# State sum of a selective scan: sixteen state products added by TensorE alone instead of by GpSimd and TensorE

**Profile.** One profiled execution on the slowest core, in us unless ns is written; L12 is line 12 of the kernel. 1 busy time (PEld: TensorE's weight loads), 2 busy tenths in 40 slices (PEclk: granted clock), 3 DMA queues, 4 the chain that ended last, 5 costly groups with the idle time before them and its releaser, 6 DMA issues.

```text
span 929.6 us, 17593 instructions
## 1 busy us (share of the span) xinstructions
PE 824.4 (89%) x6296; PEld 545.6 (59%) x6296; DVE 629.8 (68%) x1078; ACT 455.3 (49%) x982; POOL 493.0 (53%) x475
## 2 busy tenths in 40 slices
PE   4056768778899999999999999999999999999996
PEld 1033444444445777777777777776776776855442
DVE  5967887888433766666666766766766756866666
ACT  4643555553334665465455555554554554623222
POOL 2956687775141564454454454553644544636881
PEclk8579898988899999999999999999999999999998
DMA  7500040000203002002002001010020020022311
GB/s 265 243 1 1 1 157 25 1 1 1 91 1 136 1 2 92 1 2 91 0 0 90 0 7 83 0 63 27 0 90 0 0 91 1 2 92 68 114 45 45
DMA packets 10008, 44.82 MB, mean 48 GB/s; under 512 B 2848, under 2 KB 2912, under 8 KB 6000
## 3 DMA queue, kind: packets, MB, share of 16 engines
q1 hardware_dynamic: 8016, 44.11, 12.6%
q10 hardware_dynamic: 1952, 0.19, 0.2%
HBM read 43.18 MB, written 1.11 MB: 48 GB/s over the span
## 4 chain that ended last, share of the span: by engine, by line
PE 75%; DVE 13%; issue 6%; POOL 4%; ACT 2%; DMA 1%; SPq 0%; DVEq 0%; POOLq 0%; ACTq 0%
PE PO L1188 13%; PE PTT L1169 9%; PE PG L1119 8%; PE PS L1289 8%; PE PG L1141 8%; PE PS L1155 8%; PE PO L1002 5%; DVE PS L745 4%; PE PS L1158 4%; PE PG L1002 4%; PE PG L1129 3%; PE PS L1002 2%; POOL RB L310 1%; PE PS L1141 1%; DVE mx L861 1%
## 5 line engine op out<-in xcount | busy, mean ns | idle before, releaser
L393 POOL TENSOR_SCALAR RB<-RB,rl 128x768 f32<-128x768 f32 x128 | 116.3, 908 | 209.8 <-DVE rl L854 209.8
L601 ACT ACTIVATE RA<-PTT 128x768 f16<-128x768 f32 x126 | 102.2, 811 | 155.3 <-PE PTT L1169 155.1
L607 ACT ACTIVATE RB<-PS,negb,cq 128x768 f32<-128x768 f32 x128 | 126.7, 990 | 39.8 <-DVE negb L866 39.2
L839 DVE TENSOR_TENSOR RA<-PTT,RA 128x512 f16<-128x512 f32 (+1 forms) x256 | 130.1, 549 | 19.4 <-ACT RA L601 17.8
L861 DVE TENSOR_REDUCE mx<-PS 128x1 f32<-128x768 f32 x128 | 121.6, 950 | 25.5 <-PE PS L1158 25.0
L328 POOL TENSOR_TENSOR RB<-RB 128x512 f16<-128x512 f32 x96 | 113.9, 1186 | 8.0
L1169 PE MATMUL PTT<-ident,RB 128*128 128x128 f32 x768 | 105.1, 273 | 3.5 <-DVE RA L839 3.5
L1188 PE MATMUL PO<-RA,RB 128*128 128x128 f16 x768 | 105.5, 219 | 0.0
L1155 PE MATMUL PS<-kTc_hi,RA 128*128 (+1 forms) x256 | 96.9, 379 | 0.0
L1188 PE MATMUL PO<-RA,Vc_hi 128*128 128x128 f16 x1024 | 92.3, 219 | 1.2 <-DVE RA L844 1.2
L1169 PEld LDWEIGHTS PTT<-ident,RB 128*128 128x128 f32 x768 | 87.3, 141 | 7.6 <-issue 3.7
(11 more groups left out here) (181 smaller groups left out, 1433.2 us busy)
## 6 DMA issues: line engine op xcount, KB each, us to landing
RB<-wa SPq DMA_DIRECT2D x12, 1024.0 KB, 6.4
RB<-wb SPq DMA_DIRECT2D x12, 1024.0 KB, 4.8
RB<-scratch SPq DMA_DIRECT2D x16, 512.0 KB, 5.2
kTc_hi<-pieces SPq DMA_DIRECT2D x2, 1024.0 KB, 6.0
kTc_lo<-pieces SPq DMA_DIRECT2D x2, 1024.0 KB, 12.1
RA<-be SPq DMA_DIRECT2D x1, 2048.0 KB, 8.5
RB<-xT SPq DMA_DIRECT2D x4, 256.0 KB, 4.0
Vc_hi<-pieces SPq DMA_DIRECT2D x1, 1024.0 KB, 17.7
```

The lines of the kernel that those rows point to most:

```text
L393: pool.tensor_scalar(Pb[(s - 1) % 4], Pb[(s - 1) % 4], rl[:, k:k + 1], 1.0, ALU.mult, ALU.mult)\
L607: act.activation(Pb[s % 4], PS[s % 2][:, 0:KL], ACT.Exp, scale=cq[:, h, t:t + 1], bias=negb[:, s:s + 1], accum_out=lsum[:, s:s + 1]).then_ ...
L839: dve.tensor_tensor(pt[s % 2][1][:, k0:k1, :], PTT[:, k0 * P:k1 * P].rearrange("p (k n) -> p k n", n=P), pt[s % 2][0][:, k0:k1, :], ALU.su ...
```

**Timings so far.**

| quantity | value |
|---|---|
| median of 3 runs | 930.94 us (930.41 to 931.47) |
| profiled execution, its own time | 931.39 us |
| its span in the profile | 929.6 us |
| busy: TensorE, VectorE, ScalarE, GpSimd | 824.4, 629.8, 455.3, 493.0 us |
| GpSimd pair adds and chunk products (128x1024) | mean 2.37 and 2.39 us |
| granted TensorE clock in 120 to 150 and 150 to 180 us | 0.89 and 0.94 of full speed |

**Computes.**

```python
def _L0_attn_ref(x, A_log, D, x_proj_w, dt_proj_w, dt_proj_b):
    A = -jnp.exp(A_log)
    xp = jnp.einsum('bld,rd->blr', x, x_proj_w)
    ...
    dt = jax.nn.softplus(jnp.einsum('blr,dr->bld', dt_in, dt_proj_w) + dt_proj_b)
    dA = jnp.exp(dt[..., None] * A)
    dBx = dt[..., None] * B[:, :, None, :] * x[..., None]
    def step(h, inp):
        dA_t, dBx_t, C_t = inp
        h = dA_t * h + dBx_t
        y = jnp.einsum('bdn,bn->bd', h, C_t)
        return (h, y)
    ...
    y = jnp.moveaxis(ys, 0, 1) + D * x
    return y
...
x = _layernorm(x + _L0_attn_ref(...), axis=-1)
x = _layernorm(x + _L0_xattn_ref(x, ctx_4096, ...), axis=-1)
```

**Modification.** GpSimd's pair adds are dropped. TensorE sums all sixteen state products itself, eight for each pair, as soon as VectorE has written them; GpSimd's next dBx in each chunk waits for TensorE's sum of that pair instead of for its own add.

```diff
@@ -176,7 +176,7 @@
...
-            "zc_ready", "y_ev", "xd_ready", "u_ready", "dA_ready", "dBx_ready", "h_ready", "g_ready", "pair_added_v", "pair_added_p", "y_mm",
+            "zc_ready", "y_ev", "xd_ready", "u_ready", "dA_ready", "dBx_ready", "h_ready", "g_ready", "y_mm",
...
@@ -302,18 +302,11 @@
             def dBx(j, c):
 
                 pool.wait_ge(bb_ld[c], 16 * (j // HC + 1))
-                if j and c % 2:
+                if j:
                     pool.wait_ge(S["y_mm"], 2 * (j - 1) + c // 2 + 3)
-                elif j:
-                    pool.wait_ge(S["pair_added_p"], 2 * (j - 1) + c // 2 + 1)
                 ub = u_s.unsqueeze(1).broadcast_to([P, NPC, SX])
                 pool.tensor_tensor(W[c].rearrange("p (n t) -> p n t", n=NPC), Bb[:, c * NPC:(c + 1) * NPC, :],
                                    ub, ALU.mult).then_inc(S["dBx_ready"], 1)
-
-            def pair_add(j, pair):
-
-                pool.wait_ge(S["g_ready"], NCH * j + 2 * pair + 2)
-                pool.tensor_tensor(W[2 * pair + 1], W[2 * pair + 1], W[2 * pair], ALU.add).then_inc(S["pair_added_p"], 1)
 
             def w_piece(s, i, c, free=None):
 
@@ -348,7 +341,6 @@
             dBx(0, 3)
             for j in range(STEPS):
                 last = j == STEPS - 1
-                pair_add(j, 0)
                 if j == 0:
                     split(3)
                 if j == 6:
@@ -361,7 +353,6 @@
                 rk_of(j)
                 if not last:
                     dBx(j + 1, 1)
-                pair_add(j, 1)
                 if not last:
                     dBx(j + 1, 2)
                     dBx(j + 1, 3)
@@ -1013,14 +1004,14 @@
                 if pair == 0:
                     pe.wait_ge(S["xd_ready"], j + 1)
                     pe.wait_ge(S["r_ev"], j + 1)
-                pe.wait_ge(S["pair_added_p"], 2 * j + pair + 1)
+                pe.wait_ge(S["g_ready"], NCH * j + 2 * pair + 2)
                 for t in range(2):
                     if pair == 0:
                         pe.matmul(yp[0][:, t, :], xd[:, t * P:(t + 1) * P], ident[:, :], start=True, stop=False)
-                    for n in range(NPC):
-                        at = n * SX + t * P
-                        last = pe.matmul(yp[pair][:, t, :], W[2 * pair + 1][:, at:at + P], ident[:, :],
-                                         start=(pair == 1 and n == 0), stop=(n == NPC - 1))
+                    for m in range(2 * NPC):
+                        at = m % NPC * SX + t * P
+                        last = pe.matmul(yp[pair][:, t, :], W[2 * pair + m // NPC][:, at:at + P], ident[:, :],
+                                         start=(pair == 1 and m == 0), stop=(m == 2 * NPC - 1))
                 last.then_inc(S["y_mm"], 1)
 
             pe.sem_inc(S["v_lo"], 2)
```

**Forecast.** No engine was full; a scan step of 22.96 us was set by a loop through k norm, transposes, V products and scans. Losing 5.6 us in 6.5 steps, about 36 us, gave 967 us, range 950 to 979.

**After the run.** The changed kernel takes 949.65 us (median of 4 runs, 947.38 to 950.18) against 931.21 us (930.41 to 933.42) of the kernel before on the same chip: 18.4 us slower. Its profiled execution, the fastest of the four, took 947.38 us, with a span of 945.6 us against 929.6 us.

The account below looks back on a forecast made before the run.

Parts of the forecast that it names:

- Slower: For the whole kernel, the prediction gave a slower time chance 0.91, the same 0.03 and faster 0.06.
- the sum over the steps: Scan stage: six to seven steps have the late link; 6.5 times 5.6 us, about 36 us of loss.
- the number of steps: Scan stage: six to seven steps were to lose time, counted as 6.5; the last makes no next product.
- the loss in a step: Scan stage: root near 167.3 us instead of 161.16, VectorE's k norm 5.9 us later; 5.6 us a step was counted.
- the adds removed: Two GpSimd adds a step, claimed off the path because TensorE was busy with the k products until the add ended.
- The y sums: TensorE's sixteen recorded y passes of each pair double; eight take 1.06 us, so each sum grows by about 2.1 us.
- the sum of the first pair: TensorE, directly after the k products: its end moves from 158.64 to near 162.9 us, two extra times 2.1 us later.
- The way to the other side: TensorE's clock stays up, V products fall from 3.96 to 2.75 us, root in time: 922 us; chance of faster 0.06.

**Why the prediction was wrong in its size and right in its direction.**

**Main cause of the measured outcome.** From step 2 on, dropping the adds put TensorE's y sum into the loop that sets the length of a step: k norm, transposes, V products, y sum, k products, y sum, GpSimd's next product, the root, the next k norm. The root stood behind that product in GpSimd's order, and the product now waited for TensorE. With the root moved ahead of the product and nothing else altered, the changed kernel took 909.2 us instead of 949.65 us. With half of the y passes left out and the order kept, it took 928.88 us. So both the length of the sums and the order are in the loop. The added load on TensorE by itself costs nothing that shows: with the order altered it is all still there, and the kernel is faster than the one before.

**Slower: right.** The prediction said that the root would come late because it stands behind a product that must wait for a doubled y sum, and that VectorE would wait for it. The trace has it so: the product waits 4.12 us for the sum, VectorE 4.37 us for the root.

**The time, 967 us in a range of 950 to 979: wrong; it took 949.65 us.** The step that failed is the sum over the steps, 6.5 times 5.6 us, about 36 us, all as loss. In the profiled executions five intervals between the steps' k normalisations lost 23.2 us together, 4.6 us each on average, and the first two steps gained 6.7 us, which leaves 16.5 us. Of the 20 us between the two sums, 8.4 come from the number of steps, 6.7 from the gain and 4.8 from the loss in a step.

- *The gain was not in the sum.* The prediction held that the adds removed were not on the path any more, and put what they gave back at nothing. It had looked at one step in the middle of the stage; in two others the kernel before even had an add on its chain (2.36 us each, at 111.22 and 198.21). In steps 0 and 1 VectorE also multiplies, adds and subtracts tensors that lie wholly in SBUF, and beside GpSimd's adds such an instruction took 2.61 and 3.25 us instead of 1.22 and 1.23 us. With the adds put back in those two steps, into memory that nobody reads, two of these instructions returned to 3.25 and 2.61 us and the time rose from 949.65 to 954.08 us. With the change made in those two steps alone the kernel took 927.83 us against 931.93 us of the kernel before, run beside it, 4.1 us less. VectorE's instruction ended 1.08 us after the GpSimd add beside it, about its own length when alone. The Trainium skill, "SBUF — State Buffer", section "SBUF: two separate sides", says that of a VectorE instruction with two SBUF inputs and a GpSimd instruction that reads SBUF, the one that starts first holds the port pair they share for its whole length, and that the other one waits. The trace agrees: the adds had begun first, and VectorE's instruction ended after them. VectorE's scans and products with an operand in PSUM kept 2.29 and 1.22 to 1.23 us beside GpSimd.
- *The y sums were priced too high.* The prediction took 2.1 us for sixteen more recorded passes, twice the 1.06 us of a group of eight. In sequence the next group starts before the end that is recorded for the last: 32 passes of the second pair took 3.57 us on the chain, so sixteen more cost 1.79 us. Twice a step this is 0.66 us of the one microsecond by which 5.6 us exceeded the 4.6 us measured. TensorE also took up idle time: the 0.38 us that it had waited ahead of the second transposes of a step are gone. In the step that the prediction read, the sum of the first pair ended 22.38 us after the last k normalisation instead of 19.99, 2.4 us later where the prediction had 4.2.
- *The number of steps was too high.* Five intervals lost time, not six or seven: VectorE did not wait for the root in step 1, nor in step 7, where no product stands ahead of it. In step 0 it waited 6.50 us instead of 4.19, but still began its k norm 1.60 us earlier.

**The way to the other side: wrong for this kernel, and what was needed for it is now known.** The prediction's strongest rival was that longer sums keep TensorE's clock up and the V products short, at 922 us. As changed this did not occur, and the clock even fell a little: TensorE stood 5.30 us ahead of the transposes instead of 3.52, the granted clock from step 1 to step 6 was 0.88 of full speed instead of 0.92, and in those five steps the twelve V products took 4.5 us on the chain instead of 4.0, on average. That half microsecond is part of the 4.6 us lost in a step, and the prediction's sum did not have it. With the root first the idle time was 0.84 us, the clock 1.00, and the same products took 2.59 us. The order alone does not give this: in the kernel before, with the same altered order, TensorE still stood idle for 3.51 us, the V products took 5.29 us, and the time was 928.75 us. The Trainium skill, "TensorE: Matmul & The Clock Gate", section "Wait — 56ns, not 53.3ns?", gives start to start times of 426.7 ns at 1.2 GHz and 215.7 ns at 2.4 GHz for products of 512 columns; the trace agrees, with 12 of them in 2.59 us (216 ns each) where the granted clock was 1.00, and 5.04 us (420 ns each) in the changed kernel's slowest step, nearly all at 1.2 GHz.

What stays open: how the 20 us that the changed kernel with the root first gains on the kernel before with the root first (909.2 against 928.75) divide between the clock, the free GpSimd and the contention in the first steps. The traces part them only by place: 9.3 us are there at the k normalisation of step 1 (85.85 against 95.13), and 9.2 us come between it and that of step 7 (209.99 against 228.48). In the middle of the stage it is the clock: of two steps set side by side, 19.88 us (127.13 to 147.01) against 22.82 us (139.56 to 162.38), the V products on the chain take 2.59 against 5.08 us and the transposes ahead of them 0.66 against 1.12, and this is the whole difference; from the first scan behind them to the next k normalisation both take 11.4 us. What the first 9.3 us are made of is not shown.

**What to carry to other kernels.**

When a release moves from one engine to another, look at what stands behind the released instruction in its engine's order: here a root of 1.65 us that needed nothing of the y sum waited for it, and moving it turned a kernel that was 2% slower into one 2% faster. Before calling work on GpSimd free, look in every stage, the start above all, at the VectorE instructions beside it whose inputs both lie in SBUF. And price a series of small matmuls by the time from first start to last end, not by the recorded duration of a part.

**What the runs showed of the hardware that was not expected.**

- GpSimd and VectorE did not share the way to SBUF but took turns: VectorE instructions of 1.22 to 1.23 us beside a GpSimd add or product ended 1.08 to 1.09 us after it, in the three cases that the traces of the kernel before show, though they had begun only 0.62 to 1.04 us after its start. It goes the other way too: GpSimd's product of 2.35 us took 3.20 us when it began beside a VectorE subtraction of two tensors in SBUF.
- Cutting TensorE's idle time within a step from 5.30 to 0.84 us came with a granted clock of 1.00 instead of 0.88 and nearly halved the V products behind it (5.12 to 2.75 us in the timeline), though TensorE had no less work.
